# Mixture-of-experts stage of a graph kernel: products are transposed between the gate half and the other half of the first up-projection

## The chip, the cores and the metric

The kernel runs on one core of a Trainium2 chip. The metric is device time in microseconds (us), the median of several runs; lower is better. TensorE (PE) multiplies matrices into PSUM banks, VectorE (DVE) and ScalarE (ACT) read PSUM and work element by element, GpSimd (POOL) gathers and scatters rows, SyncE (SP) issues transfers. Each engine works through its own instructions in order; they meet at semaphores.

## The reference, cut to what matters

```
x = x + graph_attention(layernorm(x), ...)            # 3125 nodes, 53125 edges
flat = layernorm(x)                                   # (3125, 256)
gates = top-2 of softmax(flat @ router_w.T), renormalised, over 8 experts
h1 = einsum('nc,ehc->neh', flat, w1)                  # gate half, H = 682
h3 = einsum('nc,ehc->neh', flat, w3)                  # other half
y  = einsum('neh,ech->nec', silu(h1) * h3, w2)        # down-projection
x  = x + einsum('ne,nec->nc', gates, y)
```

All inputs are fp32. The change concerns h1, h3, their product and y alone.

## The kernel before, in words

The graph part fills the first 637 us and is not touched. Then the experts' stage works through 56 tiles of 128 tokens each, sorted by expert, so that about seven tiles share one expert's weights. fp32 weights and activations are split into a high and a low part, and each product is the sum of high x high, high x low and low x high passes.

Each engine's order is written out by hand with `run(engine, 56, 4, 1, [(lag, stage), ...])`: one turn calls every listed stage, and a stage with lag 1 or 2 works on the tile that is 1 or 2 behind. The first 4 turns are written out; the rest is a loop of 4 turns. For tile t the steps are:

- `tokens_T` (PE, L1167) transposes the gathered tokens; `xT_copy` (ACT, L1129) makes their high part, `xT_low` (DVE, L2051) the low one.
- `up_first` and `up_second` (PE, both through the helper `up`, L1446) do the two up-projections: columns 0 to 383 of the gate half into bank 0 and of the other half into bank 1, then columns 384 to 681 into banks 2 and 3; 6 matmuls a bank.
- `silu_first`, `silu_second` (ACT, L1136, L1149) put SiLU of the gate half into `s_act`, `hid_first`, `hid_second` (DVE, L2035, L2040 and L2042) multiply it by the other half.
- `hidden_T` (PE, L1475) transposes the products of the tile before, 6 transposes into banks 6 and 7; `hidT_copy` (ACT, L1142, L1143) makes their high part, `hidT_low` (DVE, L2062, L2065) the low one.
- `down` (PE) multiplies the high part (L1487), the low part (L1494) and the last chunk of the high part (L1487 again); `gated` (DVE, L2079, L2082) scales the result.

When an expert's last tile is through, its weights are replaced in three steps: `hi_parts` (ACT, L549) makes the next expert's high part, a turn later `lo_piece` on DVE (L558) and one on POOL (L558) make the low part. In the profile's names `operands` are the split activations, `late` are SiLU and products, `bank` is any PSUM bank.

Of the kernel before, what the change touches and what calls it, by code (L numbers as in the profile page):

```python
# [29 lines left out]
P = 128  # L30
N, C, EDGES, EF = 3125, 256, 53125, 64
E, H = 8, 682
# [6 lines left out]
RING = 4  # L39
# [23 lines left out]
KC = C // P  # L63
HC = [(a, min(P, H - a)) for a in range(0, H, P)]
NH = len(HC)
HA = 3 * P
HB = H - HA
# [3 lines left out]
W1_AT, W3_AT, W2_AT = 0, KC * H, 2 * KC * H  # L71
WE = W2_AT + NH * C
# [3 lines left out]
SLOTS = (2 * N + E * (P - 1)) // P  # L76
# [29 lines left out]
def build(nc, x, src, src_batch, dst, dst_by_edge, dst_ends, mark_rows, wt, w_func, w_func_t, w_self_t, att_nodes, att_edge,  # L106
# [7 lines left out]
    with ExitStack() as ctx:  # L114
        def sb(name, shape, dt=fp32):
            return ctx.enter_context(nc.sbuf_tensor(name, shape, dt))

        def sem(name):
            return ctx.enter_context(nc.semaphore(name))
# [5 lines left out]
        split_w = sb("split_w", [P, 4 * WE], fp32r)  # L125
# [203 lines left out]
        xT_hi = operands[:, 0:2 * C]  # L329
        xT_lo = operands[:, 2 * C:4 * C]  # L330
# [7 lines left out]
        ps = [ctx.enter_context(nc.psum_tensor(f"bank{b}", [P, 512], fp32)) for b in range(8)]  # L338
# [81 lines left out]
        xT_psum = sem("xT_psum")  # L420
        xT_ready = sem("xT_ready")
        xT_lo_ready = sem("xT_lo_ready")
        up_a_psum = sem("up_a_psum")
        up_b_psum = sem("up_b_psum")
        silu_a = sem("silu_a")
# [64 lines left out]
        def run(eng, total, ring, peel, stages):  # L490

            def turn(r, k):
                for lag, stage in stages:
                    q, kk = divmod(k - lag, ring)
                    t = r * ring + (k - lag)
                    if isinstance(t, int) and not 0 <= t < total:
                        continue
                    stage(t, kk, r + q)  # L500
            rounds, rest = divmod(total, ring)
            for r in range(peel):
                for k in range(ring):
                    turn(r, k)
            if peel < rounds:
                with eng.Fori(peel, rounds) as r:
                    for k in range(ring):
                        turn(r, k)
            for k in range(rest + max(lag for lag, _ in stages)):
                turn(rounds + k // ring, k % ring)  # L510

        def at_least(t, n):

            return not isinstance(t, int) or t >= n
# [71 lines left out]
        def once(eng, value):  # L586

            return value if isinstance(value, int) else eng.snap(value)
# [313 lines left out]
        def _(act):  # L902
# [229 lines left out]
            def silu_first(t, k, r):  # L1132
                if at_least(t, 1):
                    act.wait_ge(hid_a_ready, t)
                act.wait_ge(up_a_psum, t + 1)
                nc.scalar.activation(s_act[:, 0:HA], ps[0][:, 0:HA], ACT.Silu).then_inc(silu_a, 1)  # L1136

            def hidT_copy(t, k, r):
# [6 lines left out]
            def silu_second(t, k, r):  # L1145
                if at_least(t, 1):
                    act.wait_ge(hid_b_ready, 2 * t)
                act.wait_ge(up_b_psum, t + 1)
                nc.scalar.activation(s_act[:, HA:H], ps[2][:, 0:HB], ACT.Silu).then_inc(silu_b, 1)  # L1149

            run(act, SLOTS, RING, 1, [(0, hi_parts), (1, silu_first), (2, hidT_copy), (0, xT_copy), (1, silu_second)])


        @block.tensor
        def _(pe):
            mm, tr = nc.tensor.matmul, nc.tensor.transpose
            pe.wait_ge(pool_consts, 4)
            pe.wait_ge(att_in, 16 * 2)
            for m in range(KC):
                for k in range(KC):  # L1160
                    last = mm(ps[7][:, 2 * m:2 * m + 2], wf_nat[:, k, m * P:(m + 1) * P], att_n[:, k, :],
                              start=(k == 0), stop=(k == KC - 1))
# [266 lines left out]
            def expert(t):  # L1429
                return pe.value_load(expert_of[0:1, bass.ds(t, 1)], min_val=0, max_val=E - 1)  # L1430
# [6 lines left out]
                if isinstance(t, int) and t == 0:  # L1437
                    stay_busy(8)

            def up(e, k, lo, n, banks):  # L1440
                at = once(pe, (e % 2) * (2 * WE) + lo)
                for bank, w in zip(banks, (W1_AT, W3_AT)):
                    passes = [(x, part * WE, c) for x, part in ((xT_hi, 0), (xT_hi, 1), (xT_lo, 0))
                              for c in range(KC)]
                    for i, (x, part, c) in enumerate(passes):
                        last = mm(bank[:, 0:n], x[:, (k % 2 * KC + c) * P:(k % 2 * KC + c + 1) * P],  # L1446
                                  split_w[:, bass.ds(at + (part + w + c * H), n)], start=(i == 0),
                                  stop=(i == len(passes) - 1))
                return last

            tile_expert = []

            def up_first(t, k, r):
                e = once(pe, expert(t))
                tile_expert.append(e)
                pe.wait_ge(xT_lo_ready, t + 1)
                pe.wait_ge(lo_split[0], e + 1)
                if at_least(t, 1):
                    pe.wait_ge(lo_split[1], e + 1)
                    pe.wait_ge(hid_a_ready, t)  # L1460
                up(e, k, 0, HA, (ps[0], ps[1])).then_inc(up_a_psum, 1)

            def up_second(t, k, r):
                e = tile_expert.pop()
                if at_least(t, 1):
                    pe.wait_ge(hid_b_ready, 2 * t)
                up(e, k, HA, HB, (ps[2], ps[3])).then_inc(up_b_psum, 1)

            def hidden_T(t, k, r):
                pe.wait_ge(hid_a_ready, t + 1)  # L1470
# [7 lines left out]
            def down(t, k, r):  # L1478
# [16 lines left out]
                       split_pairs[:, bass.ds(two, 1), W2_AT + i * C:W2_AT + (i + 1) * C], start=False, stop=False)  # L1495
                high(NH - 1).then_inc(y_psum, 1)

            run(pe, SLOTS, RING, 1, [(1, up_first), (2, hidden_T), (0, tokens_T), (1, up_second), (2, down)])


        @block.vector
        def _(dve):
# [29 lines left out]
            for t in range(TILES + 2):  # L1532
# [8 lines left out]
                if t == 2:  # L1541
                    dve.wait_ge(att_psum, 1)
                    for m in range(KC):
                        last = v.tensor_copy(att_v[:, m, :], ps[7][:, 2 * m:2 * m + 2])
# [484 lines left out]
            def high_turns():  # L2029
                link(named_at(act_at, iota_row[:, 2:E], split_act[0:1, :]))  # L2030
                named_at(act_at, first_of_e, slot_done[0:1, :], 1.0).then_inc(expert_ready, 1)

            def hid_first(t, k, r):
                dve.wait_ge(silu_a, t + 1)
                v.tensor_tensor(hid[:, k % 2, 0:HA], s_act[:, 0:HA], ps[1][:, 0:HA], ALU.mult)\  # L2035
                    .then_inc(hid_a_ready, 1)

            def hid_second(t, k, r):
                dve.wait_ge(silu_b, t + 1)
                v.tensor_tensor(hid[:, k % 2, H + HALF_P - REST:H + HALF_P], s_act[:, H - REST:H], ps[3][:, HB - REST:HB],  # L2040
                                ALU.mult).then_inc(hid_b_ready, 1)
                v.tensor_tensor(hid[:, k % 2, HA:H], s_act[:, HA:H], ps[3][:, 0:HB], ALU.mult)\  # L2042
                    .then_inc(hid_b_ready, 1)
                if isinstance(t, int) and t == 0:
                    high_turns()
# [27 lines left out]
            def gated(t, k, r):  # L2073
                e = dve.value_load(expert_of[0:1, bass.ds(t, 1)], min_val=0, max_val=E - 1)
                dve.wait_ge(y_psum, t + 1)
                if at_least(t, 2):
# [5 lines left out]
                v.scalar_tensor_tensor(y_out[:, k % 2, :], ps[5][:, 0:C], xg_flat[:, bass.ds(e, 1)], y_part[:, :],  # L2082
                                       ALU.mult, ALU.add).then_inc(y_ready, 1)

            run(dve, SLOTS, RING, 1, [(1, hid_first), (2, hidT_low), (0, xT_low), (1, hid_second), (2, gated),
                                      (0, lo_piece)])


# [52 lines left out]
```

## Time and profile before

| what | value |
|---|---|
| median of 3 runs | 1043.11 us |
| the runs | 1042.57, 1043.11, 1610.14 us |
| span of the profiled execution | 1042.6 us |
| PE busy | 847.6 us (81%) |
| DVE busy | 635.3 us (61%) |
| POOL busy | 590.1 us (57%) |
| ACT busy | 449.7 us (43%) |

The profiled execution's own time is its span here: 1042.6 us agrees with the fastest run of 1042.57, so nothing measurable lies around it. Busy shares are means over two stages with different limits; what the change is worth is read from the experts' stage alone, by stretches and by single turns. In a row of the timeline the time in brackets is the engine's idle time ahead of it and the instruction that ended it; "issue" means that the profile shows nothing that the engine waited for.

### The profile page before, as it was taken

The numbers are of one execution on the slowest core, as the hardware profiler recorded it, in microseconds if no ns is written. First come the engines' busy times: TensorE is split into PE (matmuls) and PEld (weight loads), VectorE is DVE, ScalarE is ACT, GpSimd is POOL, SyncE is SP. The second block draws the span as 40 slices with busy tenths as digits, with TensorE's granted clock in tenths as the row PEclk, the third lists the DMA queues.
The fourth block names the chain that finished last, engine by engine and source line by source line (L and its number), as shares of the span: only waits on it lengthen the run. The fifth ranks groups of instructions, "written<-read, shape, count | busy, mean of one in ns | idle before, by whom it ended". The sixth has DMA issues, their size and how long they took to land.

```text
span 1042.6 us, 19071 instructions
## 1 busy us (share of the span) xinstructions
PE 847.6 (81%) x4512; PEld 707.6 (68%) x4513; DVE 635.3 (61%) x2235; ACT 449.7 (43%) x1066; POOL 590.1 (57%) x554
## 2 busy tenths in 40 slices
PE   7946869856866776776777978999999999999995
PEld 6803445545755664664556856998898989898995
DVE  6544555656656677765677868555655555656553
ACT  4323243564565456456446752342433343342331
POOL 1277777777777777777775004545445353535332
PEclk9967989987887888888789989999999999999998
DMA  7577666565554555555454153525252422222221
GB/s 245 170 252 246 205 187 192 136 199 160 148 142 134 145 136 144 135 148 142 133 149 138 52 156 123 133 65 111 48 124 55 103 32 40 40 39 33 41 41 20
DMA packets 81157, 128.86 MB, mean 124 GB/s; under 512 B 21372, under 2 KB 56705, under 8 KB 80593
## 3 DMA queue, kind: packets, MB, share of 16 engines
q0 software_dynamic: 30720, 69.90, 29.0%
q1 hardware_dynamic: 43161, 51.59, 16.0%
q10 hardware_dynamic: 7200, 6.56, 1.8%
q8 instruction: 23, 0.38, 0.2%
q14 instruction: 53, 0.43, 0.1%
HBM read 106.86 MB, written 17.86 MB: 120 GB/s over the span
## 4 chain that ended last, share of the span: by engine, by line
PE 57%; DVE 13%; DMA 10%; issue 9%; POOL 6%; DVEq 3%; ACT 1%; SPq 0%; ACTq 0%; POOLq 0%
PE bank L1446 17%; PE bank L1380 13%; DMA early<-ztab,early 7%; PE bank L1487 7%; POOL early L835 6%; PE bank L1341 4%; PE bank L1494 3%; PE bank L1475 3%; PE bank L1167 2%; PE bank L1183 2%; PE bank L1252 2%; DVE acc L1913 2%; PE bank L1249 2%; PE bank L1220 1%; DVE early L1856 1%
## 5 line engine op out<-in xcount | busy, mean ns | idle before, releaser
L835 POOL DMA_INDIRECT early<-ztab,early x416 | 396.7, 953 | 167.2 <-issue 123.4
L1446 PE MATMUL bank<-split_w,operands 128*128 x1344 | 236.9, 325 | 3.7 <-issue 2.8
L1380 PE MATMUL bank<-early,W 128*128 128x258 f32 x832 | 230.8, 429 | 5.2 <-DVE W L1890 4.9
L1446 PEld LDWEIGHTS bank<-split_w,operands 128*128 128x128 f32 x1344 | 212.2, 190 | 9.1 <-issue 7.6
L1380 PEld LDWEIGHTS bank<-early,W 128*128 128x128 f32 x832 | 170.2, 214 | 52.7 <-issue 22.6
L882 POOL DMA_INDIRECT xg<-ttab,slot_rows x56 | 58.4, 1042 | 236.9 <-DVE late L2082 169.0
L1056 ACT ACTIVATE W<-early 128x128 f32<-128x128 f32 x208 | 91.0, 484 | 121.4 <-PE bank L1380 118.2
L1341 PE MATMUL bank<-ident,early 128*16 128x128 f32 x104 | 23.9, 376 | 126.4 <-DVE early L1873 126.4
L875 POOL DMA_INDIRECT out_rows<-late,slot_rows x56 | 103.1, 1841 | 35.0 <-issue 15.4
L1136 ACT ACTIVATE late<-bank 128x384 f32<-128x384 f32 x56 | 27.4, 490 | 200.4 <-PE bank L1446 195.4
L1341 PEld LDWEIGHTS bank<-ident,early 128*16 128x16 f32 x104 | 10.3, 119 | 138.0 <-DVE early L1873 134.8
L1487 PE MATMUL bank<-split_w,operands 128*128 x336 | 97.0, 397 | 6.1 <-ACT operands L1143 6.1
L2035 DVE TENSOR_TENSOR late<-late,bank 128x384 f32<-128x384 f32 x56 | 31.1, 555 | 87.6 <-ACT late L1136 87.6
L1487 PEld LDWEIGHTS bank<-split_w,operands 128*128 128x128 f32 x336 | 60.2, 188 | 15.4 <-issue 8.1
L1045 ACT ACTIVATE early<-iota_row,W 128x128 f32<-128x128 f32 x208 | 70.6, 387 | 0.0
L1220 PE MATMUL bank<-W,xg 128*32 128x512 f32 (+2 forms) x104 | 52.2, 636 | 18.7 <-issue 9.3
L1844 DVE TENSOR_TENSOR early<-edge_sb,early 128x4 f32<-128x4 f32 x104 | 16.6, 160 | 80.2 <-DMA early<-ztab,early 60.1
L1913 DVE SCALAR_TENSOR_TENSOR acc<-bank,W,acc 128x258 f32 x104 | 45.9, 481 | 32.1 <-issue 19.5
L1890 DVE TENSOR_SCALAR W<-iota_row,W,early 128x128 f32<-128x128 f32 x208 | 64.4, 357 | 0.3 <-issue 0.2
L2079 DVE TENSOR_SCALAR late<-bank,xg 128x256 f32<-128x256 f32 x56 | 27.1, 484 | 56.6 <-PE bank L1487 34.4
L1838 DVE TENSOR_TENSOR_SCAN W<-W,bank 16x512 f32<-16x512 f32 x26 | 31.4, 1208 | 40.9 <-PE bank L1341 40.9
L2062 DVE TENSOR_TENSOR operands<-bank,operands 128x512 fp32r<-128x512 f32 x112 | 49.7, 486 | 7.4 <-ACT operands L1142 3.2
(243 smaller groups left out, 1388.8 us busy)
## 6 DMA issues: line engine op xcount, KB each, us to landing
W<-in_wt SPq DMA_DIRECT2D x26, 512.0 KB, 4.7
W<-in_experts SPq DMA_DIRECT2D x40, 266.5 KB, 2.9
early<-ztab,early POOLq DMA_INDIRECT x416, 3.0
W<-in_experts SPq DMA_DIRECT2D x3, 2132.0 KB, 8.6
early<-in_x SPq DMA_DIRECT2D x26, 128.0 KB, 2.2
early<-ztab SPq DMA_DIRECT2D x25, 128.0 KB
early<-late SPq DMA_DIRECT2D x25, 128.0 KB
out_rows<-early ACTq DMA_DIRECT2D x25, 128.0 KB, 1.9
```

Of the source, the lines that this page charges most:

```text
L835: nc.gpsimd.indirect_dma_start(out=zg[:, k * KG + c, :], out_offset=None, in_=ztab, in_offset=bass.IndirectOffsetOnAxis(ap=src_here[:, k / ...
L875: nc.gpsimd.indirect_dma_start(out=out, out_offset=bass.IndirectOffsetOnAxis(ap=slot_rows[:, 2 * t + 1:2 * t + 2], axis=0), in_=y_out[:, k ...
L882: nc.gpsimd.indirect_dma_start(out=xg[:, k, :], out_offset=None, in_=ttab, in_offset=bass.IndirectOffsetOnAxis(ap=slot_rows[:, 2 * t:2 * t ...
L1045: last = nc.scalar.activation(dist[:, k % 2, c * P:(c + 1) * P], iota_row[:, :], ACT.Abs, bias=dst_at[:, cols(t * KG + c, 1)], scale=-1.0)
L1056: last = nc.scalar.activation(prob_hot[:, k % 3, c * P:(c + 1) * P], dist[:, k % 2, c * P:(c + 1) * P], ACT.Relu, bias=prob[:, at:at + 1], ...
L1220: last = mm(ps[1][0:end - first, 0:G], att_pad[:, GROUPS - 2 - g:GROUPS - 2 - g + end - first], vec_in[:, n % W_RING, m * G:(m + 1) * G], ...
L1341: last = mm(ps[0][0:BC, i * P:(i + 1) * P], e_ring[:, at + lo:at + lo + BC], order[:, :], start=True, stop=True)
L1380: last = mm(ps[2 + k // 2 % 2][:, 0:ZR], prob_hot[:, k % 3, c * P:(c + 1) * P], zg[:, k * KG + c, :], start=(k % 2 == 0 and c == 0), stop= ...
L1446: last = mm(bank[:, 0:n], x[:, (k % 2 * KC + c) * P:(k % 2 * KC + c + 1) * P], split_w[:, bass.ds(at + (part + w + c * H), n)], start=(i = ...
L1487: return mm(ps[5][:, 0:2 * C].rearrange("p (b c) -> p b c", c=C), hidT_hi[:, i * P:(i + 1) * P], split_pairs[:, bass.ds(two, 2), W2_AT + i ...
L1890: last = v.tensor_scalar(prob_hot[:, k % 3, c * P:(c + 1) * P], iota_row[:, :], dst_at[:, cols(t * KG + c, 1)], prob[:, at:at + 1], ALU.is ...
L1913: v.scalar_tensor_tensor(acc[:, bass.ds(to, ZR)], ps[2 + k // 2 % 2][:, 0:ZR], of[:, cols(t - 1, 1)], acc[:, bass.ds(to, ZR)], ALU.mult, A ...
```

## The change

On PE the first up-projection is cut in two stages. The new `up_first_gate` does the gate half's 6 matmuls and raises a semaphore of its own, `w1_a_psum`; then come the transposes of the tile before, and then `up_first` with the other half's 6 matmuls. `up_second` stays in one piece but raises `w1_b_psum` after its gate half. SiLU on ACT waits for these new semaphores; the multiplications on DVE now wait for the other half themselves. On DVE `hidT_low` moves ahead of `hid_first`. ACT's order is unchanged.

```diff
             def silu_first(t, k, r):
...
-                act.wait_ge(up_a_psum, t + 1)
+                act.wait_ge(w1_a_psum, t + 1)
...
             def silu_second(t, k, r):
...
-                act.wait_ge(up_b_psum, t + 1)
+                act.wait_ge(w1_b_psum, t + 1)
...
-            def up(e, k, lo, n, banks):
-                at = once(pe, (e % 2) * (2 * WE) + lo)
-                for bank, w in zip(banks, (W1_AT, W3_AT)):
...
+            def up(at, k, w, n, bank):
...
-            def up_first(t, k, r):
+            def up_first_gate(t, k, r):
                 e = once(pe, expert(t))
-                tile_expert.append(e)
+                at = once(pe, (e % 2) * (2 * WE))
+                tile_expert.append(at)
                 pe.wait_ge(xT_lo_ready, t + 1)
                 pe.wait_ge(lo_split[0], e + 1)
                 if at_least(t, 1):
                     pe.wait_ge(lo_split[1], e + 1)
                     pe.wait_ge(hid_a_ready, t)
-                up(e, k, 0, HA, (ps[0], ps[1])).then_inc(up_a_psum, 1)
+                up(at, k, W1_AT, HA, ps[0]).then_inc(w1_a_psum, 1)
+
+            def up_first(t, k, r):
+                up(tile_expert[-1], k, W3_AT, HA, ps[1]).then_inc(up_a_psum, 1)
...
-                up(e, k, HA, HB, (ps[2], ps[3])).then_inc(up_b_psum, 1)
+                up(at, k, W1_AT, HB, ps[2]).then_inc(w1_b_psum, 1)
+                up(at, k, W3_AT, HB, ps[3]).then_inc(up_b_psum, 1)
...
-            run(pe, SLOTS, RING, 1, [(1, up_first), (2, hidden_T), (0, tokens_T), (1, up_second), (2, down)])
+            run(pe, SLOTS, RING, 1, [(1, up_first_gate), (2, hidden_T), (1, up_first), (0, tokens_T), (1, up_second),
+                                     (2, down)])
...
             def hid_first(t, k, r):
                 dve.wait_ge(silu_a, t + 1)
+                dve.wait_ge(up_a_psum, t + 1)
...
             def hid_second(t, k, r):
                 dve.wait_ge(silu_b, t + 1)
+                dve.wait_ge(up_b_psum, t + 1)
...
-            run(dve, SLOTS, RING, 1, [(1, hid_first), (2, hidT_low), (0, xT_low), (1, hid_second), (2, gated),
+            run(dve, SLOTS, RING, 1, [(2, hidT_low), (1, hid_first), (0, xT_low), (1, hid_second), (2, gated),
                                       (0, lo_piece)])
```

PE in a written-out turn of the experts' stage, before: the last matmuls of the gate half (bank 0), the other half (bank 1), the transposes into banks 6 and 7, the tokens' transposes into bank 4. ISA rows set addresses.

```order
L1446 MATMUL bank0<-split_w,operands 128x384 x3
L1446 ISA
L1446 MATMUL bank1<-split_w,operands 128x384
L1446 ISA
L1446 MATMUL bank1<-split_w,operands 128x384
L1446 ISA
L1446 MATMUL bank1<-split_w,operands 128x384
L1446 ISA
L1446 MATMUL bank1<-split_w,operands 128x384 x3
L1471 REGISTER_ALU [waits hid_a_ready]
L1475 MATMUL bank6<-ident,late 128x128 [waits hidT_lo_ready,hid_b_ready]
```

The same place of PE in the changed kernel (its lines are a few higher: L1445 is the up-projection, L1479 the transposes):

```order
L1445 MATMUL bank0<-split_w,operands 128x384 x3
L1475 REGISTER_ALU [waits hid_a_ready]
L1479 MATMUL bank6<-ident,late 128x128 [waits hidT_lo_ready,hid_b_ready]
L1479 MATMUL bank6<-ident,late 128x128 x3
L1479 MATMUL bank7<-ident,late 128x128 x2
L1445 ISA
L1445 MATMUL bank1<-split_w,operands 128x384
```

The 6 transposes and their waits now stand between bank 0 and bank 1; nothing else on PE changed places.

DVE behind the weight split of a turn (L558), before:

```order
L558 TENSOR_TENSOR split_w<-W,split_w 128x2842
L583 UNCONDITIONAL_BRANCH
L2035 TENSOR_TENSOR late<-late,bank1 128x384 [waits silu_a]
L2062 TENSOR_TENSOR operands<-bank6,operands 128x512 [waits hidT_hi_ready,y_psum]
L2062 TENSOR_TENSOR operands<-bank7,operands 128x128 [waits hidT_hi_ready]
L2065 TENSOR_TENSOR operands<-bank7,operands 64x128
L2051 TENSOR_TENSOR operands<-bank4,operands 128x256 [waits xT_ready]
L2040 TENSOR_TENSOR late<-late,bank3 128x42 [waits silu_b]
```

and in the changed kernel:

```order
L560 TENSOR_TENSOR split_w<-W,split_w 128x2842
L585 UNCONDITIONAL_BRANCH
L2069 TENSOR_TENSOR operands<-bank6,operands 128x512 [waits hidT_hi_ready,y_psum]
L2069 TENSOR_TENSOR operands<-bank7,operands 128x128 [waits hidT_hi_ready]
L2072 TENSOR_TENSOR operands<-bank7,operands 64x128
L2041 TENSOR_TENSOR late<-late,bank1 128x384 [waits up_a_psum,silu_a]
L2058 TENSOR_TENSOR operands<-bank4,operands 128x256 [waits xT_ready]
L2047 TENSOR_TENSOR late<-late,bank3 128x42 [waits up_b_psum,silu_b]
```

The first product (L2035, now L2041) moved behind the three parts of the low part; the tokens' low part (L2051, now L2058) keeps its place behind the four.

## Rows read from the trace of the kernel before

**Rows 1.** Stretches: window, length, busy us (instructions) by engine, clock, DMA, GB/s

```profile
core 0: us, PE busy (x) PEld busy (x) DVE busy (x) ACT busy (x) POOL busy (x), PEclk, DMA share, GB/s
...
650.00:700.00 50.00, 49.44 (x319) 46.85 (x318) 27.15 (x67) 17.95 (x37) 24.36 (x17) 1.00 0.46 104
```

**Rows 2.** Waits of PE, 640 us to the end: total us, times, longest

```profile
PE bank L1487 <- ACT operands L1143: 6.1, 8, 1.4
PE bank L1494 <- DVE operands L2065: 5.6, 6, 1.0
PE bank L1446 <- issue: 2.8, 7, 0.6
PE bank L1446 <- DVE operands L2051: 0.6, 1, 0.6
```

**Rows 3.** Timeline of an ordinary turn: start, us, engine, line, operation, count

```profile
733.30 2.26 PE L1446 MATMUL bank<-split_w,operands 128*128 x12
...
735.40 0.82 PE L1475 MATMUL bank<-ident,late 128*128 128x128 f32 x6
...
736.19 1.89 PE L1446 MATMUL bank<-split_w,operands 128*128 x12
...
737.79 0.29 DVE L2065 TENSOR_TENSOR operands<-bank,operands 64x128 fp32r<-64x128 f32 x1
737.92 1.32 PE L1487 MATMUL bank<-split_w,operands 128*128 x5
...
739.07 0.75 PE L1494 MATMUL bank<-split_w,operands 128*128 x5
...
739.89 2.30 PE L1446 MATMUL bank<-split_w,operands 128*128 x12
```

**Rows 4.** Timeline of the copy turn behind it

```profile
740.23 3.86 ACT L549 ACTIVATE split_w<-W  x2 [1.64 <-PE bank L1487]
...
744.36 0.60 ACT L1142 ACTIVATE operands<-bank 128x512 fp32r<-128x512 f32 x1
...
745.45 1.43 PE L1487 MATMUL bank<-split_w,operands 128*128 x5 [0.73 <-ACT operands L1143]
...
746.22 0.43 DVE L2051 TENSOR_TENSOR operands<-bank,operands 128x256 fp32r<-128x256 f32 x1
...
747.60 2.36 PE L1446 MATMUL bank<-split_w,operands 128*128 x12
```

**Rows 5.** Timeline of the split turn behind that

```profile
749.87 3.12 DVE L558 TENSOR_TENSOR split_w<-W,split_w  x1 [0.92 <-issue]
...
751.15 0.38 ACT L1143 ACTIVATE operands<-bank 128x256 fp32r<-128x256 f32 x1
...
752.90 0.55 DVE L2035 TENSOR_TENSOR late<-late,bank 128x384 f32<-128x384 f32 x1
753.37 0.88 DVE L2062 TENSOR_TENSOR operands<-bank,operands 128x512 fp32r<-128x512 f32 x2
...
754.59 0.43 DVE L2051 TENSOR_TENSOR operands<-bank,operands 128x256 fp32r<-128x256 f32 x1
...
754.61 0.85 PE L1494 MATMUL bank<-split_w,operands 128*128 x5 [0.98 <-DVE operands L2065]
...
756.08 0.44 PE L1446 MATMUL bank<-split_w,operands 128*128 x1 [0.39 <-issue]
```

**Rows 6.** Timeline of PE, end of the split turn with the shortest wait

```profile
946.97 0.85 PE L1494 MATMUL bank<-split_w,operands 128*128 x5 [0.66 <-DVE operands L2065]
...
948.47 0.79 PE L1446 MATMUL bank<-split_w,operands 128*128 x3 [0.42 <-issue]
```

**Rows 7.** Groups by line, 640 us to the end: count, busy us, mean ns, idle before

```profile
L558 DVE TENSOR_TENSOR split_w<-W,split_w x6 | 18.7, 3121 | 5.6 <-issue 5.6
```

**Rows 8.** Timeline of DVE and of PE, second turn of the stage

```profile
641.61 0.42 DVE L2051 TENSOR_TENSOR operands<-bank,operands 128x256 fp32r<-128x256 f32 x1
...
642.42 0.79 PE L1446 MATMUL bank<-split_w,operands 128*128 x3 [0.62 <-DVE operands L2051]
```

**Rows 9.** Stretch behind the split turn that ends at 798.9 (columns as rows 1)

```profile
798.90:802.80 3.90, 3.89 (x14) 3.81 (x15) 0.63 (x2) 0.00 (x0) 3.44 (x3) 0.56 0.34 99
```

More of the change, by code:

```diff
@@ L422, in build @@
         xT_lo_ready = sem("xT_lo_ready")
+        w1_a_psum = sem("w1_a_psum")
+        w1_b_psum = sem("w1_b_psum")
         up_a_psum = sem("up_a_psum")
@@ L1438, in tokens_T @@
                     stay_busy(8)
-            def up(e, k, lo, n, banks):
-                at = once(pe, (e % 2) * (2 * WE) + lo)
-                for bank, w in zip(banks, (W1_AT, W3_AT)):
[L1443 to L1448, printed above, removed]
+            def up(at, k, w, n, bank):
+                passes = [(x, part * WE, c) for x, part in ((xT_hi, 0), (xT_hi, 1), (xT_lo, 0)) for c in range(KC)]
+                for i, (x, part, c) in enumerate(passes):
+                    last = mm(bank[:, 0:n], x[:, (k % 2 * KC + c) * P:(k % 2 * KC + c + 1) * P],
+                              split_w[:, bass.ds(at + (part + w + c * H), n)], start=(i == 0),
+                              stop=(i == len(passes) - 1))
                 return last
             tile_expert = []
-            def up_first(t, k, r):
+            def up_first_gate(t, k, r):
                 e = once(pe, expert(t))
-                tile_expert.append(e)
+                at = once(pe, (e % 2) * (2 * WE))
+                tile_expert.append(at)
                 pe.wait_ge(xT_lo_ready, t + 1)
@@ L1460, in up_first @@
                     pe.wait_ge(hid_a_ready, t)
-                up(e, k, 0, HA, (ps[0], ps[1])).then_inc(up_a_psum, 1)
+                up(at, k, W1_AT, HA, ps[0]).then_inc(w1_a_psum, 1)
+            def up_first(t, k, r):
+                up(tile_expert[-1], k, W3_AT, HA, ps[1]).then_inc(up_a_psum, 1)
             def up_second(t, k, r):
-                e = tile_expert.pop()
+                at = once(pe, tile_expert.pop() + HA)
                 if at_least(t, 1):
                     pe.wait_ge(hid_b_ready, 2 * t)
-                up(e, k, HA, HB, (ps[2], ps[3])).then_inc(up_b_psum, 1)
+                up(at, k, W1_AT, HB, ps[2]).then_inc(w1_b_psum, 1)
+                up(at, k, W3_AT, HB, ps[3]).then_inc(up_b_psum, 1)
             def hidden_T(t, k, r):
```

## The prediction

> **What bounds the kernel now.** I read the stretches first, since the change touches only the last stage, the experts (from 637 us to the end). In it TensorE is busy 49.44 of 50 us between 650 and 700 us, at a granted clock of 1.00, while VectorE is busy 27.15 us and ScalarE 17.95 us [rows 1]. So TensorE sets the pace, and a change pays only where TensorE stands still. The waits of TensorE over the whole stage are the second view [rows 2]: 6.1 us for ScalarE's copy of the transposed products (8 times), 5.6 us for VectorE's low part of them (6 times), 2.8 us of "issue" (7 times), 0.6 us for the low part of the tokens: 15.1 us in all, 1.4% of the span. No order of work in this stage can win more than that and what hangs on it directly, so a gain of 2% is out of reach.
>
> Third comes an ordinary turn (one turn of the five stages, as the kernel repeats it per tile), in order of time [rows 3]. The first up-projection's 12 matmuls start at 733.30, the 6 transposes of products at 735.40, the second up-projection at 736.19, the down-projection's high products at 737.92, its low products at 739.07, and the next turn's first matmul at 739.89: 6.59 us with no idle time in front of any row. The low part that the low products need is finished at 737.79 + 0.29 = 738.08, so 0.99 us early. With 56 tiles and the twelve turns below, some 42 turns are of this kind.
>
> Fourth come the two disturbed turns that each of six expert changes brings; they follow each other. In the **copy turn** [rows 4] ScalarE first makes the next expert's high weights (3.86 us from 740.23), so its copies of the transposed products come late and TensorE waits 0.73 us ahead of the high products (745.45). This turn takes 747.60 - 739.89 = 7.71 us. In the **split turn** [rows 5] VectorE makes the next expert's low weights (3.12 us from 749.87), then does the first product (752.90), then the low part of the transposed products (from 753.37 on), and TensorE waits 0.98 us ahead of the low products (754.61). A further 0.39 us of "issue" stands ahead of the next turn's first matmul (756.08). This turn takes 8.48 us.
>
> **The change part by part.** I count against the profiled execution: its span of 1042.6 us is the lowest of the three runs (1042.57) and stands 0.5 us below the median of 1043.11.
>
> *SiLU waits for the gate half alone.* ScalarE can start its SiLU some 6 matmuls sooner. In an ordinary turn nobody is waiting for it: no idle time stands in front of any TensorE row [rows 3]. Cost and gain 0; the cover is TensorE's own full turn. In the copy turn ScalarE starts SiLU when its weight copy ends, long after both halves are done, so nothing moves there either. The products on VectorE get the waits that SiLU gives up (for the other half); those halves end before the down-projection starts, so these waits are over when VectorE comes to them.
>
> *The transposes move 6 matmuls forward.* In an ordinary turn 12 matmuls take 735.40 - 733.30 = 2.10 us, so the transposes start 1.05 us sooner, and with them the copies and the low part. The slack of 0.99 us ahead of the low products grows to about 2 us. What they read, the previous tile's products, is written in the turn before, ahead of that turn's last VectorE work, and stays so. Gain 0 on a TensorE that has no gap.
>
> *Two more changes between up-projection and transposes per turn.* The nearest rows are the changes that stand there already. From the first of 8 transposes to the second up-projection are 736.19 - 735.40 = 0.79 us, 0.10 us each, and the 12 matmuls behind take 737.92 - 736.19 = 1.73 us, 0.144 us each [rows 3]. Nothing is left over at either border, so I take 0. The lower bound is 0. As upper bound I take an array that runs empty at the new borders: the row of 6 transposes spans 0.82 us against 6 x 0.10, a tail of 0.22 us, and 55 such tails are +12 us.
>
> *VectorE does the low part before the first product.* This is the term that counts. In the split turn the low part can start where the first product starts today, at 752.90 instead of 753.37: its inputs, ScalarE's copies, are done at 751.15 + 0.38 = 751.53 [rows 5]. So the low part ends 0.47 us sooner and TensorE goes on 0.47 us sooner. Today's waits there are 5.6 us over six turns [rows 2], the shortest 0.66 us [rows 6], so each can give up its 0.47 us in full; there are six such weight splits on VectorE [rows 7]. That is 6 x -0.47 = **-2.8 us**. Whether the turn's end follows depends on what the 0.39 us of "issue" hang on. From the low products' start to the next turn's first matmul it is 756.08 - 754.61 = 1.47 us, and 948.47 - 946.97 = 1.50 us in the turn with the shortest wait [rows 5, 6]: nearly constant, as if TensorE's instruction stream were held at the low products and took that long to come to the next turn. I take this reading. The low part of the tokens, which the next turn also needs, does not move: the same instructions stand ahead of it, in another order, and it ends at 754.59 + 0.43 = 755.02 as before. The hand-over from it to TensorE is short where nothing else is in the way, 642.42 - (641.61 + 0.42) = 0.39 us [rows 8], so it would let TensorE go at 755.41, ahead of the 756.08 - 0.47 = 755.61 that I expect.
>
> The Trainium skill speaks against this reading: by its page Perfetto Trace Analysis, section "Tensor Engine Instruction (MATMUL, LD_WEIGHTS)", a matmul waits for its semaphore in a queue behind the sequencer, which is free to fetch what follows. By that the stream would not be held at the low products, and the sum would be that of the first rival below.
>
> *The same swap in the copy turn.* There ScalarE is late, not VectorE. The high copy ends at 744.36 + 0.60 = 744.96, and the low part already starts about then; TensorE's start at 745.45 hangs on ScalarE and stays. But the first product now stands between the low part and the tokens' low part, which ends at 746.22 + 0.43 = 746.65 today: 0.47 us and some 0.06 us of hand-over later, 747.18. With 0.39 us of hand-over TensorE could go at 747.57; it goes at 747.60 today. Cost 0, but only just; bounds 0 and, if today's whole gap of 0.95 us were needed, +0.53 us each.
>
> *Start and end of the stage.* The first tiles wait for tables that VectorE makes, the last for one chain of transposes, copies and down-projection; neither gets shorter. 0.
>
> Sum: -2.8 us, so 1039.8 against the profiled execution and 1043.1 - 2.8 = **1040.3 us** against the median.
>
> **Rivals.**
> 1. *The turn's end hangs on the tokens' low part.* In favour: "issue" names no one, and that part ends 0.95 us (copy turn) and 1.06 us (split turn) ahead of the next turn. Against: the 0.39 us hand-over [rows 8]. Then the split turn gains nothing, since this part doesn't move, and the copy turn loses 0.53 us: 6 x 0.53 = +3.2 us, 1046.3 us, slower than before. It decides from a hand-over of more than 0.42 us on. Chance 0.14. The rule of Perfetto Trace Analysis in the Trainium skill, above, would lead here.
> 2. *The extra changes cost.* At 0.1 us per turn 55 x 0.1 = +5.5 us, net 1045.8; at the upper bound net 1052.3. Against: no gap at today's borders [rows 3]. Chance 0.08.
> 3. *The slow stretch goes too.* Behind the split turn that ends at 798.9 the granted clock was 0.56 for 3.9 us [rows 9], for most of it the lower level of 1.2 GHz; that lost some 3.9 x 0.44 = 1.7 us. Idle time of TensorE stands ahead of it, yet the five like turns are not followed by one. With shorter waits it may not come: -1.7 us, 1038.6. Chance 0.15. A second one would cost as much, 1042.0, and lies inside the range.
> 4. *Nothing moves*, as the split turn's wait is replaced by another, or more moves than the rows show. 1043 us, or a few us to either side beyond the cases above. Chance 0.05.
>
> The forecast itself has 0.58.
>
> **How the numbers follow.** The predicted time is the forecast's, 1040.3. The range of 1038 to 1046.5 holds the forecast with one slow stretch more or less, rivals 1 and 3 and the milder half of rival 2. A measurement of this kernel tells about 2% (21 us) from no change. Faster by that would need more than all the waits in rows 2; slower would need 0.4 us and more in each turn, nearly twice the upper bound of rival 2. So 0.01 faster, 0.97 within, 0.02 slower.
>
> **What would show it.** Ordinary turns stay at 6.6 us with TensorE without a gap; the wait for VectorE's low part falls from 5.6 to about 2.8 us, six times still; the wait for ScalarE's copies stays near 6.1 us; split turns take 8.0 us, copy turns 7.7 us. Rival 1 would show as copy turns of 8.2 us, rival 2 as ordinary turns above 6.65 us. The prediction is wrong if copy turns change by more than 0.1 us, or if the wait for the low part goes altogether.

## The result, and the profile after

The changed kernel takes 1035.84 us (median of 5 runs, 1035.33 to 1037.16); the kernel before took 1045.32 us (median of 5). One of those five took 1610.14 us and is left out of the ratio. The ratio is 0.9913, 95% interval 0.9894 to 0.9932: some 9 us faster, three times the 2.8 us that the prediction expected, and below its range. The profiled executions agree: a span (first to last instruction) of 1033.5 us against 1042.6.

To see where it came from, I cut the experts' stage into turns, each from the first matmul of the first up-projection to the next one, for every kernel's trace in the same way. "Turn 3b" is the one behind the third split turn, where the half clock stood [rows 9].

| kernel | copy turn (mean of 6) | split turn (mean of 6) | ordinary turn (median) | turn 3b | sum of 53 turns |
|---|---|---|---|---|---|
| before | 7.61 | 8.49 | 6.635 | 8.28 | 370.7 |
| after | 6.79 | 7.98 | 6.647 | 6.75 | 361.6 |

Copy turns give 6 x 0.82 = 5.0 us, split turns 6 x 0.51 = 3.1 us, turn 3b 1.5 us; the other 40 turns lose 0.4 us together. That is some 9.1 us of 53 turns' 370.7, the whole difference of the spans.

TensorE's waits from 637 us on, after; total us, times, longest (to be held against [rows 2]):

```profile
PE bank L1498 <- DVE operands L2072: 3.2, 6, 0.6
PE bank L1491 <- ACT operands L1145: 2.8, 2, 1.6
PE bank L1445 <- issue: 1.9, 6, 0.6
PE bank L1169 <- DMA xg<-ttab,slot_rows: 0.8, 1, 0.8
PE bank L1445 <- DVE operands L2058: 0.5, 1, 0.5
```

The wait for VectorE's low part fell from 5.6 to 3.2 us and still comes six times, as forecast. But the wait for ScalarE's copies fell from 8 times to 2, and those two are the first tile and the last: in the six copy turns no idle time is put down to it any more. The prediction had it stay near 6.1 us.

The copy turn after, in order of time (to be held against [rows 4]); ScalarE's second SiLU is L1151, its weight copy L551:

```profile
735.87 0.42 ACT L1151 ACTIVATE late<-bank 128x298 f32<-128x298 f32 x1 [0.52 <-PE bank L1445]
738.04 3.86 ACT L551 ACTIVATE split_w<-W  x2 [1.75 <-issue]
...
738.17 0.39 PE L1491 MATMUL bank<-split_w,operands 128*128 x1
...
738.40 1.21 PE L1445 MATMUL bank<-split_w,operands 128*128 x6
...
742.65 0.38 ACT L1145 ACTIVATE operands<-bank 128x256 fp32r<-128x256 f32 x1
...
743.24 1.43 PE L1491 MATMUL bank<-split_w,operands 128*128 x5
...
745.40 1.33 PE L1445 MATMUL bank<-split_w,operands 128*128 x6
```

The weight copy starts 0.36 us ahead of the turn's first matmul (738.04 against 738.40). Before, it started 0.34 us behind it (740.23 against 739.89 in [rows 3, 4]). So ScalarE is free earlier in the turn, its copies end earlier, and the down-projection (743.24) has no idle time attributed to them. The row that explains it is the second SiLU in the turn ahead. In the trace of before it reads:

```profile
738.17 0.42 ACT L1149 ACTIVATE late<-bank 128x298 f32<-128x298 f32 x1 [0.77 <-PE bank L1446]
```

It ends at 738.59, and the weight copy follows 1.64 us later. After, it ends at 736.29 and the copy follows 1.75 us later. The distance is nearly the same; the SiLU moved, and the copy with it. The copy also starts ahead of the end of TensorE's last down-projection matmul of the turn before (738.17 + 0.39 = 738.56), so it did not need that matmul, which [rows 4] name as its releaser; the change leaves the copy's own waits alone.

The turn shown is one of two (7.00 and 7.03 us) in which the copy starts only some 0.35 us ahead. The high products still start 0.21 us behind ScalarE's last copy there (743.03 to 743.24), as they did before, where L1143 runs from 744.84 for 0.40 us (745.24 to 745.45). So a rest of the wait is left, though no idle time is put down to it. In the other four the copy starts 0.75 to 0.95 us ahead, and the turn takes 6.63 to 6.76 us, as an ordinary one or nearly so.

The split turn after (to be held against [rows 5]):

```profile
747.66 3.12 DVE L560 TENSOR_TENSOR split_w<-W,split_w  x1 [0.92 <-issue]
...
750.70 0.88 DVE L2069 TENSOR_TENSOR operands<-bank,operands 128x512 fp32r<-128x512 f32 x2
751.60 0.29 DVE L2072 TENSOR_TENSOR operands<-bank,operands 64x128 fp32r<-64x128 f32 x1
...
751.94 0.85 PE L1498 MATMUL bank<-split_w,operands 128*128 x5 [0.47 <-DVE operands L2072]
752.39 0.42 DVE L2058 TENSOR_TENSOR operands<-bank,operands 128x256 fp32r<-128x256 f32 x1
...
753.29 0.97 PE L1445 MATMUL bank<-split_w,operands 128*128 x4 [0.27 <-issue]
```

The low part follows the weight split at once, and TensorE's wait is 0.47 us instead of 0.98. From the low products to the next turn's first matmul are 753.29 - 751.94 = 1.35 us, and from the end of the tokens' low part (752.81) 0.48 us.

### The profile page after: what moved, and what is told of

Its sections match the earlier page's. It is cut to its first block, busy times and chain, and to the rows that moved or that the text cites. A ratio compares the mean times of both kernels' runs of the same rounds, so it can differ in the third digit from the quotient of the medians.

```text
span 1033.5 us, 19169 instructions
## 1 busy us (share of the span) xinstructions
PE 840.7 (81%) x4512; PEld 701.0 (68%) x4513; DVE 630.6 (61%) x2235; ACT 454.5 (44%) x1066; POOL 590.7 (57%) x554
## 4 chain that ended last, share of the span: by engine, by line
PE 60%; DVE 14%; DMA 10%; issue 7%; POOL 6%; DVEq 2%; ACT 0%; SPq 0%; POOLq 0%; ACTq 0%
PE bank L1445 20%; PE bank L1382 12%; DMA early<-ztab,early 7%; PE bank L1491 7%; POOL early L837 6%; PE bank L1343 4%; PE bank L1479 3%; PE bank L1498 3%; PE bank L1169 2%; DVE acc L1918 2%; PE bank L1185 2%; PE bank L1251 2%; PE bank L1254 2%; PE bank L1222 1%; DVE early L1861 1%
## 5 line engine op out<-in xcount | busy, mean ns | idle before, releaser
L1445 PE MATMUL bank<-split_w,operands 128*128 x1344 | 247.4, 327 | 2.4 <-issue 1.9
L1382 PE MATMUL bank<-early,W 128*128 128x258 f32 x832 | 228.4, 425 | 6.4 <-DVE W L1895 6.1
L1445 PEld LDWEIGHTS bank<-split_w,operands 128*128 128x128 f32 x1344 | 210.0, 189 | 7.6 <-issue 5.5
L1491 PE MATMUL bank<-split_w,operands 128*128 x336 | 96.8, 396 | 2.9 <-ACT operands L1145 2.8
L1491 PEld LDWEIGHTS bank<-split_w,operands 128*128 128x128 f32 x336 | 60.4, 188 | 11.2 <-issue 3.8
L1034 ACT ACTIVATE early<-bank 128x32 f32<-128x32 f32 x26 | 5.1, 197 | 109.1 <-PE bank L1356 109.1
```

The costliest lines, as they stand in the source:

```text
L1382: last = mm(ps[2 + k // 2 % 2][:, 0:ZR], prob_hot[:, k % 3, c * P:(c + 1) * P], zg[:, k * KG + c, :], start=(k % 2 == 0 and c == 0), stop= ...
L1491: return mm(ps[5][:, 0:2 * C].rearrange("p (b c) -> p b c", c=C), hidT_hi[:, i * P:(i + 1) * P], split_pairs[:, bass.ds(two, 2), W2_AT + i ...
```

## The experiments

Theory A: copy turns got shorter because the second SiLU ends sooner and ScalarE's weight copy follows it at much the same distance. Theory B: because the transposes come sooner. Theory C: because of VectorE's swap. The first four kernels take the change apart.

**1. Only the SiLUs wait for the gate half alone.** Edit to the changed kernel:

```diff
-            run(pe, ..., [(1, up_first_gate), (2, hidden_T), (1, up_first), (0, tokens_T), ...])
+            run(pe, ..., [(1, up_first_gate), (1, up_first), (2, hidden_T), (0, tokens_T), ...])
-            run(dve, ..., [(2, hidT_low), (1, hid_first), (0, xT_low), ...])
+            run(dve, ..., [(1, hid_first), (2, hidT_low), (0, xT_low), ...])
```

> Only the SiLUs wait for the gate half alone; the order of TensorE and of VectorE is that of the kernel before. Theory A (the copy turns got shorter because the second SiLU ends 0.8 to 0.9 us sooner in the turn before, and ScalarE's weight copy starts a fixed 1.3 to 1.7 us behind that SiLU): the weight copy starts some 0.7 us ahead of the copy turn's first matmul instead of 0.1 us behind it, copy turns take about 6.8 us instead of 7.6, split turns stay at 8.5, total 5 us below the kernel before (0.995). Theory B (the copy turns got shorter because the transposes come sooner): copy turns stay at 7.6 us, total unchanged. Theory C (the copy turns got shorter by VectorE's swap): unchanged too.

Measured: 0.9937 of the kernel before (0.9917 to 0.9956), 1038.03 us. Copy turns 6.78, split turns 8.52, ordinary 6.633, turn 3b 6.73 us. ScalarE and TensorE around a copy turn and the split turn behind it:

```profile
736.32 0.42 ACT L1151 ACTIVATE late<-bank 128x298 f32<-128x298 f32 x1
738.47 3.87 ACT L551 ACTIVATE split_w<-W  x2 [1.73 <-issue]
...
738.86 2.26 PE L1445 MATMUL bank<-split_w,operands 128*128 x12
...
752.84 0.85 PE L1498 MATMUL bank<-split_w,operands 128*128 x5 [0.92 <-DVE operands L2072]
```

The copy follows the SiLU by 1.73 us and starts 0.39 us ahead of the turn; the split turn's wait is nearly the old one. Theory A holds, without transposes or swap. The further 1.5 us are turn 3b, which lost its slow stretch here too.

**2. Only VectorE's swap.** Edit to the kernel before:

```diff
-            run(dve, ..., [(1, hid_first), (2, hidT_low), (0, xT_low), ...])
+            run(dve, ..., [(2, hidT_low), (1, hid_first), (0, xT_low), ...])
```

> Only VectorE does the low part of the transposed products before the first product; all else as in the kernel before. Theory of the prediction: split turns take 0.47 us less each (8.0 instead of 8.5), copy turns unchanged at 7.6, total -2.8 us (0.997). Rival (the split turns' gain needs the transposes sooner): split turns unchanged at 8.5 us. Theory C: copy turns shorter by 0.8 us, total -8 us.

Measured: 0.9963 (0.9940 to 0.9986), 1041.98 us. Copy turns 7.60, split turns 7.96, turn 3b 6.74 us. TensorE in a copy turn and in the split turn behind it:

```profile
751.22 1.42 PE L1487 MATMUL bank<-split_w,operands 128*128 x5 [0.72 <-ACT operands L1143]
...
759.92 0.86 PE L1494 MATMUL bank<-split_w,operands 128*128 x5 [0.51 <-DVE operands L2065]
```

The old wait for ScalarE beside the new, halved one for VectorE: the swap is the split turns' gain, and theory C falls.

The copy turn also shows what the turn's end hangs on. First a row of the kernel before, whose other rows are in [rows 4], then experiment 2:

```profile
745.90 0.29 DVE L2065 TENSOR_TENSOR operands<-bank,operands 64x128 fp32r<-64x128 f32 x1
```

```profile
751.67 0.29 DVE L2065 TENSOR_TENSOR operands<-bank,operands 64x128 fp32r<-64x128 f32 x1
...
752.46 0.42 DVE L2051 TENSOR_TENSOR operands<-bank,operands 128x256 fp32r<-128x256 f32 x1
...
753.34 2.39 PE L1446 MATMUL bank<-split_w,operands 128*128 x12
```

From the end of the products' low part to the next turn's first matmul it is 1.41 us before (746.19 to 747.60) and 1.38 us here (751.96 to 753.34), although the tokens' low part now ends 0.46 us ahead of that matmul and not 0.95. So the turn's end hangs on the products' low part, not on the tokens'.

**3. Only the transposes move.** Edit to the changed kernel (and VectorE's order as before):

```diff
-                act.wait_ge(w1_a_psum, t + 1)
+                act.wait_ge(up_a_psum, t + 1)
-                act.wait_ge(w1_b_psum, t + 1)
+                act.wait_ge(up_b_psum, t + 1)
```

> Only the transposes stand between the gate half and the other half; the SiLUs wait for both halves and VectorE's order is that of the kernel before. Theory A: copy turns stay at 7.6, split turns at 8.5, ordinary turns get the 0.01 to 0.03 us of two more borders, total +0.5 to +1 us. Theory B: copy turns take about 6.8 us, total -5 us.

Measured: 1.0055 (1.0035 to 1.0074), 1050.95 us: slower by some 5.7 us. Theory B falls for the most part: copy turns take 7.44 us, not 6.8. Theory A's own number was missed as well: ordinary turns take 6.752 us, and the turns at the end of each loop round of four 7.00. Three rows of an ordinary turn inside a round, then a turn at a round's end, in order of time:

```profile
763.60 0.29 DVE L2072 TENSOR_TENSOR operands<-bank,operands 64x128 fp32r<-64x128 f32 x1
...
764.46 0.75 PE L1498 MATMUL bank<-split_w,operands 128*128 x5
...
765.27 1.32 PE L1445 MATMUL bank<-split_w,operands 128*128 x6
...
769.27 0.39 ACT L1145 ACTIVATE operands<-bank 128x256 fp32r<-128x256 f32 x1
...
770.32 0.29 DVE L2072 TENSOR_TENSOR operands<-bank,operands 64x128 fp32r<-64x128 f32 x1
...
771.19 0.75 PE L1498 MATMUL bank<-split_w,operands 128*128 x5
...
771.78 0.39 PE L1491 MATMUL bank<-split_w,operands 128*128 x1
...
772.30 0.44 PE L1445 MATMUL bank<-split_w,operands 128*128 x1
```

ScalarE does the first SiLU ahead of the copies, and with the other half now behind the transposes that SiLU, and so the copies, come late. The low part ends at 770.61, 0.58 us ahead of the low products, which still do not wait. Yet the next turn's first matmul comes 0.52 us behind the last one instead of 0.23 (739.89 against 739.66 in an ordinary turn before). In the kernel before the lead was 0.99 us [rows 3]. Inside a round nearly the same lead of 0.57 us (763.89 to 764.46) leaves no such gap, so the lead alone does not decide. What does is the time from the low part's end to the next turn's first matmul: 1.38 us here (763.89 to 765.27) and 1.69 us at the round's end (770.61 to 772.30). In the turns of all eleven traces it is never below 1.37 us inside a round, and never below 1.68 us where a round ends and the next begins. A low part that comes later than that allows costs time, although no wait is shown at the low products themselves.

**4. The changed kernel, but the second SiLU waits for both halves.**

```diff
-                act.wait_ge(w1_b_psum, t + 1)
+                act.wait_ge(up_b_psum, t + 1)
```

> The changed kernel, but the second SiLU waits for both halves again. Theory A: the weight copy starts late again, copy turns go back to about 7.6 us, split turns stay at 7.9 to 8.0, total about 5 us above the changed kernel (0.996 of the kernel before). Theories B and C: copy turns stay at 6.8 us, total as the changed kernel (0.991).

Measured: 0.9958 (0.9938 to 0.9978), 1040.72 us. Copy turns 7.63, split turns 7.93 us, and ScalarE reads

```profile
740.92 0.42 ACT L1151 ACTIVATE late<-bank 128x298 f32<-128x298 f32 x1 [1.34 <-PE bank L1445]
742.93 3.86 ACT L551 ACTIVATE split_w<-W  x2 [1.59 <-PE bank L1491]
```

One semaphore undone and the copy turns' whole gain is gone. The bracket again names TensorE (L1491), as [rows 4] did; the distance to the SiLU's end, 1.59 us, is nearly the same as where "issue" is named (1.73 and 1.75 us).

**5. The changed kernel without the transposes' move.** The first edit of experiment 1 alone (VectorE's swap stays).

> The changed kernel without the move of the transposes: SiLUs wait for the gate half alone and VectorE does the low part before the first product, but all 12 matmuls of the first up-projection stand ahead of the transposes again. Theory A (the whole gain is the second SiLU's in the copy turns plus VectorE's swap in the split turns, and the move adds nothing once these two are there): copy turns 6.8, split turns 7.9 to 8.0, ordinary turns 6.63 to 6.65 us, time as the changed kernel (0.991 of the kernel before) within 0.2%. Rival (the parts need each other: without the earlier transposes VectorE's low part in split turns or the copies in copy turns come later again): copy turns above 7.2 or split turns above 8.2 us, time 0.994 or more.

Measured: 0.9939 (0.9924 to 0.9953), 1038.26 us. Copy turns 6.80, split turns 7.96, ordinary turns 6.636 us; 53 turns sum to 361.2 us against 361.6 with the move. Its TensorE waits:

```profile
PE bank L1498 <- DVE operands L2072: 3.2, 6, 0.7
PE bank L1491 <- ACT operands L1145: 2.1, 2, 1.1
PE bank L1445 <- issue: 1.8, 6, 0.6
PE bank L1169 <- DMA xg<-ttab,slot_rows: 1.5, 1, 1.5
PE bank L1445 <- DVE operands L2058: 1.2, 2, 0.8
```

The last two rows lie ahead of the 53 turns, at the start of the stage. In the experts' stage the move that gives the change its name is worth nothing, as theory A says. The timed ratio is 0.26% above the changed kernel's, with intervals that overlap; the stage does not show that difference, and where it lies stays open. The start of the stage varies between profiles (the fourth turn's first matmul stands between 649.0 and 657.0 us).

**6. VectorE's weight split in two halves, in two successive turns.** Edit to the changed kernel; `split_lo_part` is the old subtraction on a part of the columns, the last part raises the semaphore:

```diff
-                split_named(dve, split_both, t, lambda e: split_lo(dve, v, e, 0))
+                split_named(dve, split_both, t, lambda e: split_lo_part(e, 0, HALF_LO, False))
+            def lo_rest(t, k, r):
...
+                split_named(dve, split_both, t, lambda e: split_lo_part(e, HALF_LO, PIECES[0][1], True))
-            run(dve, ..., (1, hid_second), (2, gated), (0, lo_piece)])
+            run(dve, ..., (1, hid_second), (1, lo_rest), (2, gated), (0, lo_piece)])
```

> The changed kernel with VectorE's weight split of 3.1 us cut into two halves of about 1.6 us in two successive turns (the second half between the second product and the scaling of the next turn); it relies on every expert having more than three tiles. Theory A (what is left of the split turn's 1.3 us over an ordinary turn is VectorE's one long instruction ahead of the low part, and the gap at the turn's end follows from that wait): split turns fall from 7.9 to about 6.7 us, total some 7 us below the changed kernel (0.984 to 0.986 of the kernel before). Rival (the gap at the turn's end has another cause): the wait for the low part goes, but the turn keeps 0.4 to 0.6 us, total 3 to 4 us below the changed kernel.

Measured: 0.9895 (0.9878 to 0.9913), 1035.18 us: no better than the changed kernel. Split turns fall to 6.75 us, wait and end gap both, as the theory says; but the turn behind each takes 7.75 us. VectorE's two halves, GpSimd's own weight split (L560) and TensorE:

```profile
700.90 1.64 DVE L2083 TENSOR_TENSOR split_w<-W,split_w  x1 [0.97 <-issue]
...
703.45 3.81 POOL L560 TENSOR_TENSOR split_w<-W,split_w  x1
...
704.96 3.82 DVE L2083 TENSOR_TENSOR split_w<-W,split_w  x1
...
711.51 0.65 PEld L1498 LDWEIGHTS bank<-split_w,operands 128*128 128x128 f32 x5 [0.52 <-DVE operands L2072]
```

The same amount of work takes 1.64 us alone and 3.82 us where it starts beside GpSimd's split (3.65 to 3.82 us over the six); the low products wait for VectorE again, one turn later (PEld is TensorE's weight load).

**7. The kernel before once more**, unedited.

> The kernel before, profiled once more: does the stretch at half clock behind the third split turn come again? If it belongs to the kernel's idle times, the turn behind the third split turn takes about 8.2 us again; if it is chance, it takes 6.7 us here and the experts' stage is 1.6 us shorter than in the first profile.

Measured: copy turns 7.58, split turns 8.56 us, 1044.11 us in one run, and turn 3b 8.29 us. Its stretch there (columns as [rows 1]), and the same stretch of the changed kernel:

```profile
798.30:802.30 4.00, 4.00 (x16) 3.96 (x17) 0.51 (x2) 0.14 (x1) 3.54 (x3) 0.57 0.35 101
```

```profile
794.90:798.90 4.00, 3.96 (x27) 3.89 (x28) 1.83 (x6) 1.75 (x4) 3.54 (x3) 1.00 0.35 78
```

Granted clock 0.57 here (for most of it the lower level of 1.2 GHz) and 1.00 there. The stretch came in both profiles of the kernel before. It is absent in experiment 1 (copy turns shorter, split turns as before) and in 2 and 4 (the reverse), so shortening either of the two disturbed turns ahead of it is enough. It is absent in experiment 3 too, where both are long (7.51 and 8.68 us, against 7.44 and 8.74 before), so their length alone does not bring it. What exactly sets it off stays open.

**8. The halves placed away from GpSimd's split.** Edit to experiment 6; the table gets one more column of zero:

```diff
-                split_named(dve, split_both, t, lambda e: split_lo_part(e, 0, HALF_LO, False))
+                split_named(dve, split_both, t + 1, lambda e: split_lo_part(e, 0, HALF_LO, False))
-            run(dve, ..., (1, hid_second), (1, lo_rest), (2, gated), (0, lo_piece)])
+            run(dve, ..., (1, hid_second), (0, lo_rest), (2, gated), (0, lo_piece)])
```

> The changed kernel with VectorE's weight split in two halves again, but the first half now runs early in the copy turn, in the time in which VectorE waits for the late copies, and the second ahead of the scaling at that turn's end, away from GpSimd's own weight split; it too relies on every expert having more than three tiles. Theory (the second half took 3.8 instead of 1.6 us in the run with halves because GpSimd's split ran beside it): both halves take about 1.6 us, split turns 6.7 to 6.9 us, no turn behind them above 7 us, total some 7 us below the changed kernel (0.984 to 0.986 of the kernel before). Rival (the second half is slow wherever it stands): it takes 3.8 us again, the split turns stay near 8 us, total as the changed kernel.

Measured: 0.9829 (0.9803 to 0.9855), 1026.85 us, 7.7 us below the changed kernel in the runs beside it (experiment 9). Copy turns 6.80, split turns 6.73, the turns behind them 6.64 us. VectorE's halves (L2084 here) and GpSimd's split:

```profile
738.35 1.64 DVE L2084 TENSOR_TENSOR split_w<-W,split_w  x1 [1.37 <-ACT split_w L551]
...
742.49 1.63 DVE L2084 TENSOR_TENSOR split_w<-W,split_w  x1
```

```profile
747.65 3.83 POOL L560 TENSOR_TENSOR split_w<-W,split_w  x1
```

and all of TensorE's waits from 637 us on:

```profile
PE bank L1491 <- ACT operands L1145: 2.2, 2, 1.1
PE bank L1445 <- DVE operands L2059: 0.8, 1, 0.8
```

Both halves take 1.6 us, and with the wait for the low part the "issue" ahead of the next turn goes too. This version beats both kernels; it needs experts of more than three tiles, as these inputs have.

**9. The changed kernel once more**, beside experiment 8.

> The changed kernel once more, beside the run above on one chip: 0.991 of the kernel before, copy turns 6.6 to 7.0, split turns 7.8 to 8.4 us, no half-clock stretch behind the third split turn. If that stretch comes here, its absence was chance.

Measured: 0.9910 (0.9876 to 0.9944), 1034.54 us; copy turns 6.77, split turns 7.99, turn 3b 6.76 us, all as expected.

## Why the prediction was wrong

- **The step that failed** is the term of the SiLUs that wait for the gate half alone, put at "Cost and gain 0", with its copy-turn half, "nothing moves there either". It is worth 5.0 us. Copy turns went from 7.61 to 6.79 us; a change of more than 0.1 us there was the prediction's own sign of being wrong. I asked who waits for the SiLU's result, and nobody does. I did not ask what stands behind it on ScalarE. The next expert's weight copy does, and it starts 1.59 to 1.75 us behind the second SiLU's end in the rows shown above (1.21 to 1.82 us over all copies of these traces). The rows had a hint: [rows 4] show the copy with 1.64 us of idle time ahead, and I took the bracket's "PE bank L1487" for its cause. TensorE's last matmul happened to end just then. Experiments 1 and 4 put the 5.0 us on that one semaphore.
- **VectorE's swap** was right in place and mechanism. The term was -2.8 us and measured -3.1 us in the changed kernel's turns; experiment 2 gives 0.53 us per turn. The wait was forecast to fall from 5.6 to about 2.8 us and fell to 3.2 us only. The rest came from the turn's end, which the prediction held to be nearly constant: from the low products to the next turn it was 1.47 us before and is 1.35 us after. Why it was 0.1 us longer before stays open.
- **"The same swap in the copy turn" at 0** could not show itself in the changed kernel, as the turn it spoke of hardly has that wait any more. Experiment 2 shows it: copy turns of 7.60 against 7.61 us.
- **Rival 1** (the turn's end hangs on the tokens' low part with 0.95 us) is out: 0.48 us lie between in the split turn after, 0.46 us in experiment 2's copy turn, and there the turn's end did not move. What I took instead, an instruction stream held until the products' low part is there, fits all traces (the floor of 1.37 us in experiment 3) and experiment 8 (no wait, no gap). It is not shown directly. So the time that I drew from the rule of the Trainium skill's Perfetto Trace Analysis, section "Tensor Engine Instruction (MATMUL, LD_WEIGHTS)", did not come: by it split turns would gain nothing, and they gained 0.51 us. No run shows the queue itself.
- **Rival 3** (the slow stretch goes) came true: 1.5 us of the 1.7 us priced. It had 0.15. I read it as chance; experiment 7 shows that it repeats.
- **The borders** between up-projection and transposes, taken at 0: ordinary turns went from 6.635 to 6.647 us with the move and 6.636 without it (experiment 5), so 0.01 us a turn. Rival 2's price of 0.1 us did appear in experiment 3, where the copies come late; the changed kernel and experiment 4 (6.646 us) have the same borders without it, so it goes with the late first SiLU and not with the borders.
- **The base** was low. The forecast went by the median of 1043.11 us of three runs; the later medians of the kernel before are 1044.55 to 1045.32 us. So the forecast and its range stood some 1.4 to 2.2 us too low, which does not explain the miss: it makes it larger. The profiled execution's own time was also misread as its span. Beside each later span (1033.5 for the run of 1035.33 us) lie 1.8 to 2.0 us, so the profile of 1042.6 us belongs to a time near 1044.5; that touched only the 1039.8.
- **The range** missed because its lower end knew only the swap and the slow stretch.

## What to carry to other kernels

When an instruction moves earlier, look not only at who waits for its result, but also at what its own engine does next: a rare, long job queued behind it starts earlier too, and that can be the whole gain. A releaser named in a bracket is the last thing that ended before the start; if the distance to the engine's own preceding instruction stays much the same from turn to turn and kernel to kernel, that instruction is the better candidate, and an edit that moves it alone tells (experiments 1 and 4). And a long, rare job on an engine that is otherwise half idle is best cut and laid into the holes of the very turns that it disturbs (experiment 8: 7.7 us).

## What the runs showed of the hardware that was not expected

A subtraction of half the low weights on VectorE takes 1.63 to 1.64 us alone and 3.65 to 3.82 us beside GpSimd's subtraction, which takes 3.81 to 3.85 us in either case. The Trainium skill's page SBUF — State Buffer, section "Who interferes with whom", says that a VectorE instruction with two SBUF inputs contends with a GpSimd instruction that reads SBUF; the traces agree, with the whole loss on VectorE.

The first matmul of a turn came 0.52 us behind the last one in experiment 3, at the end of a loop round, although the data were 0.58 us early at the step before; with 0.99 us of lead it came after 0.23. Over all traces a turn's first matmul never came less than 1.37 us behind the end of the low part that the turn before needs, and less than 1.68 us where a loop round ends and the next begins.
